# Probabilities times values in three f16 passes instead of one f32 product, and other forms for two small VectorE operations

### Which function is being tuned?

```python
xn = layernorm(x)                                   # x: 4 x 1024 x 256
q  = rope(rmsnorm(xn @ Wq + bq)); lk = rope(rmsnorm(xn @ Wlk + blk)); lv = xn @ Wlv + blv   # 16 heads of 128
ck, cv = compressed keys and values, one entry for 4 tokens (256 entries)
sc = q @ ck.T * scale, causal;  tv, ti = top_k(sc, 8)
e  = exp(tv - max(tv));  pw = e / maximum(e.sum(), 1e-9);  ctx_sparse = sum(pw * cv[ti])
pl = softmax(q @ window(lk).T * scale)              # 128 keys before and 128 own
ctx_local = pl @ window(lv)
s  = ((ctx_sparse + ctx_local) * 0.5) @ Wo + bo
g  = silu(fwht(silu(xn @ W1.T) * (xn @ W3.T)) @ W2.T)
out = x + s * g
```

### Which lines change?

The values are kept as two f16 halves: ScalarE copies the high half out of PSUM (scaled by 0.5), and VectorE subtracts it for the low half. The turned probabilities likewise: ScalarE writes the high half, VectorE subtracts in the next step of lag, and the product moves from five to six steps behind. The product becomes three f16 passes. The factor 2 of the guard is gone (the 0.5 of the values stands in for it). The guard is a reduction over pairs (sum, 1e-9) instead of a tensor_scalar, and the shift reads and writes strided views of 6 values, of which two are used. The output product's timetable moves by one step.

```diff
-LAG_EXP, LAG_SEL, LAG_SCALE, LAG_TURN, LAG_PV = 1, 2, 3, 4, 5
+LAG_EXP, LAG_SEL, LAG_SCALE, LAG_TURN, LAG_LOW, LAG_PV = 1, 2, 3, 4, 5, 6
...
-         WOUT: tuple(QT * q + 11 for q in range(QUADS - 2)) + (LAST - 3, LAST - 1)}
+         WOUT: tuple(QT * q + 12 for q in range(QUADS - 2)) + (LAST - 3, LAST - 1)}
...
-        st = sb("st", [P, 2, 10], F32)
-        nm = sb("nm", [P, 2, 2], F32)
-        den, rden = sb("den", [P, 2, 2], F32), sb("rden", [P, 4, 2], F32)
+        st = sb("st", [P, 2, 16], F32)
+        nm = sb("nm", [P, 2, 9], F32)
+        den, rden = sb("den", [P, 2, 2, 2], F32), sb("rden", [P, 4, 2], F32)
+        larger = sb("larger", [P, 2, 2], F32)
...
-        pt = sb("pt", [P, 2, W], F32)
+        pth, ptl = sb("pth", [P, 2, W], F16), sb("ptl", [P, 2, W], F16)
...
-                act.activation(vf[:, j, :, :].rearrange("p h d -> p (h d)"), bank_of(VAL, n)[:, :],
-                               ACT.Copy).then_inc(v_done, 1)
+                act.activation(vh[:, j, :, :].rearrange("p h d -> p (h d)"), bank_of(VAL, n)[:, :],
+                               ACT.Copy, scale=0.5).then_inc(v_hi, 1)
...
-                act.activation(pt[:, i, 0:cols], turned_bank(m)[:, 0:cols], ACT.Copy).then_inc(pt_ready, 1)
+                act.activation(pth[:, i, 0:cols], turned_bank(m)[:, 0:cols], ACT.Copy).then_inc(pt_hi, 1)
...
-                dve.tensor_scalar(nm[:, i, :], st[:, i, 0:9:8], 0.1 * NEG, nrq[:, q % QB, h:h + 1], ALU.max,
+                two_threes = st[:, i, :].rearrange("p (a b) -> p a b", a=2)[:, :, 0:3]
+                three_twos = nm[:, i, :].rearrange("p (a b) -> p a b", a=3)[:, :, 0:2]
+                dve.tensor_scalar(three_twos, two_threes, 0.1 * NEG, nrq[:, q % QB, h:h + 1], ALU.max,
                                   ALU.mult).then_inc(max_done, 1)
...
-                dve.tensor_scalar(den[:, i, :], den[:, i, :], DEN_MIN, 2.0, ALU.max, ALU.mult).then_inc(den_done, 1)
+                dve.tensor_reduce(larger[:, i, :], den[:, i, :, :], AX.X, ALU.max).then_inc(den_done, 1)
...
+            def values_low(n):
+
+                j = n % KT
+                dve.wait_ge(v_hi, n + 1)
+                dve.scalar_tensor_tensor(vl[:, j, :, :].rearrange("p h d -> p (h d)"), bank_of(VAL, n)[:, :], 0.5,
+                                         vh[:, j, :, :].rearrange("p h d -> p (h d)"), ALU.mult,
+                                         ALU.subtract).then_inc(v_done, 1)
+
+            def turned_low(m):
+
+                i = m % 2
+                dve.wait_ge(pt_hi, m + 1)
+                cols = (CHUNKS[split_tile(m)[2]] + 2) * P
+                dve.tensor_tensor(ptl[:, i, 0:cols], turned_bank(m)[:, 0:cols], pth[:, i, 0:cols],
+                                  ALU.subtract).then_inc(pt_ready, 1)
...
+                if 0 <= m - LAG_LOW < TILES:
+                    turned_low(m - LAG_LOW)
                 for kind, n in JOBS[m]:
                     if kind == PROJ:
                         add_bias(n)
+                    elif kind == VAL:
+                        values_low(n)
...
-                jobs = [cvf[:, n, :] for n in range(CHUNKS[t])] + [vf[:, t, h, :], vf[:, t + 1, h, :]]
+                jobs = [(cvh[:, n, :], cvl[:, n, :]) for n in range(CHUNKS[t])] + \
+                    [(vh[:, j, h, :], vl[:, j, h, :]) for j in (t, t + 1)]
                 for n, v in enumerate(jobs):
                     cols = slice(n * P, n * P + P)
-                    ins = pe.matmul(to[:, h * P:h * P + P], v, pt[:, i, cols], start=(n == 0),
-                                    stop=(n == len(jobs) - 1))
+                    ins = split_product(to[:, h * P:h * P + P], v, (pth[:, i, cols], ptl[:, i, cols]), n == 0,
+                                        n == len(jobs) - 1)
                 ins.then_inc(pv_done, 1)
...
-                ending = m - LAG_PV >= TILES - 3
+                ending = m - LAG_TURN >= TILES - 2
```

More of the change, by code:

```diff
@@ L203, in program @@
         kh, kl = sb("kh", [P, HG, KVR], F16), sb("kl", [P, HG, KVR], F16)
-        vf = sb("vf", [P, KT, HG, D], F32)
+        vh, vl = sb("vh", [P, KT, HG, D], F16), sb("vl", [P, KT, HG, D], F16)
         YB, SB, FB = 5, 2, 4
@@ L250, in program @@
         ckh, ckl = sb("ckh", [P, C], F16), sb("ckl", [P, C], F16)
-        cvf = sb("cvf", [P, C // P, D], F32)
+        cvh, cvl = sb("cvh", [P, C // P, D], F16), sb("cvl", [P, C // P, D], F16)
         sloc = sb("sloc", [P, 2, 2 * P], F32)
         marked = sb("marked", [P, 2, C], F32)
-        st = sb("st", [P, 2, 10], F32)
-        nm = sb("nm", [P, 2, 2], F32)
-        den, rden = sb("den", [P, 2, 2], F32), sb("rden", [P, 4, 2], F32)
+        st = sb("st", [P, 2, 16], F32)
+        nm = sb("nm", [P, 2, 9], F32)
+        den, rden = sb("den", [P, 2, 2, 2], F32), sb("rden", [P, 4, 2], F32)
+        larger = sb("larger", [P, 2, 2], F32)
         prob = sb("prob", [P, 4, W], F32)
-        pt = sb("pt", [P, 2, W], F32)
+        pth, ptl = sb("pth", [P, 2, W], F16), sb("ptl", [P, 2, W], F16)
         hid = sb("hid", [P, HALVES * FC, HW], F32)
@@ L305, in program @@
         set_done, tabk_ready, tabq_ready = sem("set_done"), sem("tabk_ready"), sem("tabq_ready")
+        small_set = sem("small_set")
         had_step, had_done = sem("had_step"), sem("had_done")
@@ L309, in program @@
         bv_done = sem("bv_done")
+        v_hi, cv_hi, pt_hi = sem("v_hi"), sem("cv_hi"), sem("pt_hi")
         wo_hi, wo_lo, ctx_hi, ctx_lo = sem("wo_hi"), sem("wo_lo"), sem("ctx_hi"), sem("ctx_lo")
@@ L572, in _ @@
             pool.memset(prob[:, :, :], 0.0).then_inc(set_done, 1)
+            pool.memset(st[:, :, :], 0.0).then_inc(small_set, 1)
+            pool.memset(den[:, :, :, :], DEN_MIN).then_inc(small_set, 1)
             for k in range(KC):
@@ L687, in exps @@
                                scale=rq[:, q % QB, h:h + 1])
-                act.activation(prob[:, h, C:W], sloc[:, i, :], EXP, bias=nm[:, i, 1:2],
-                               scale=rq[:, q % QB, h:h + 1], accum_out=den[:, i, 1:2]).then_inc(exp_done, 1)
+                act.activation(prob[:, h, C:W], sloc[:, i, :], EXP, bias=nm[:, i, 4:5],
+                               scale=rq[:, q % QB, h:h + 1], accum_out=den[:, i, 1, 0:1]).then_inc(exp_done, 1)
             def scale(m):
@@ L808, in compressed_values @@
                 act.wait_ge(cv_turned, 1)
-                act.activation(cvf[:, :, :], X[:, 0:C].rearrange("p (e d) -> p e d", e=ET),
-                               ACT.Copy).then_inc(cv_done, 1)
+                act.activation(cvh[:, :, :], X[:, 0:C].rearrange("p (e d) -> p e d", e=ET),
+                               ACT.Copy, scale=0.5).then_inc(cv_hi, 1)
             def plain_weights():
@@ L959, in top8 @@
                     dve.wait_ge(q_negated, q + 1)
+                if m == 0:
+                    dve.wait_ge(small_set, 2)
                 by_itself(dve)
@@ L984, in select @@
                 dve.scalar_tensor_tensor(prob[:, h, 0:ns], marked[:, i, 0:ns], 0.5 * PICKED, SC[m % 3][:, 0:ns],
-                                         ALU.is_ge, ALU.mult, accum_out=den[:, i, 0:1]).then_inc(sum_sel, 1)
+                                         ALU.is_ge, ALU.mult, accum_out=den[:, i, 0, 0:1]).then_inc(sum_sel, 1)
             def guard(m):
@@ L989, in guard @@
                 dve.wait_ge(sum_sel, m + 1)
-                dve.tensor_scalar(den[:, i, :], den[:, i, :], DEN_MIN, 2.0, ALU.max, ALU.mult).then_inc(den_done, 1)
+                dve.tensor_reduce(larger[:, i, :], den[:, i, :, :], AX.X, ALU.max).then_inc(den_done, 1)
             def factors(m):
                 dve.wait_ge(den_done, m + 1)
-                dve.reciprocal(rden[:, m % HG, :], den[:, m % 2, :]).then_inc(sel_done, 1)
+                dve.reciprocal(rden[:, m % HG, :], larger[:, m % 2, :]).then_inc(sel_done, 1)
             def row_statistics(n):
@@ L1093, in compressed_low, with compressed_values_low @@
                 dve.tensor_tensor(ckl[:, :], T[:, 0:C], ckh[:, :], ALU.subtract).then_inc(comp_done, 1)
+            def compressed_values_low():
+                dve.wait_ge(cv_hi, 1)
+                dve.scalar_tensor_tensor(cvl[:, :, :], X[:, 0:C].rearrange("p (e d) -> p e d", e=ET), 0.5, cvh[:, :, :],
+                                         ALU.mult, ALU.subtract).then_inc(cv_done, 1)
+            def values_low(n):
[10 more added lines that the diff above has]
+                                  ALU.subtract).then_inc(pt_ready, 1)
             def hidden(n):
@@ L1164, in _ @@
             compressed_low()
+            compressed_values_low()
             low(2)
```

### What does the profiler show before the change?

How to read it: one execution, slowest core, us unless ns; L and a number is a source line. 1 busy time by engine, 2 the same in 40 slices (tenths; PEclk the granted TensorE clock), 3 DMA queues, 4 the chain that set the end, 5 groups by cost and what they waited for, 6 DMA issues and landing times.

```text
span 323.0 us, 7080 instructions; the slowest of 8 cores (318.3 to 323.0 us)
## 1 busy us (share of the span) xinstructions
PE 298.5 (92%) x2202; PEld 238.7 (74%) x2202; DVE 246.8 (76%) x881; ACT 240.6 (74%) x632; POOL 210.6 (65%) x295
## 2 busy tenths in 40 slices
PE   8399978889998999999989899989999999999986
PEld 8388864657875878786768677657888777998774
DVE  0887546879997788779998999968798859776553
ACT  1245545799899798989797797978987769686660
POOL 2227524978887474649989999968877556551360
PEclk9899998999999999999999999999999999999999
DMA  6996260212300020006200200020000000000000
GB/s 145 307 318 228 67 260 1 66 35 67 94 5 3 0 68 0 17 19 229 67 2 0 69 0 31 13 91 1 0 2 3 0 2 1 3 0 19 0 19 32
DMA packets 6565, 18.45 MB, mean 57 GB/s; under 512 B 608, under 2 KB 2784, under 8 KB 6016
## 3 DMA queue, kind: packets, MB, share of 16 engines
q1 hardware_dynamic: 6528, 18.00, 18.0%
HBM read 17.48 MB, written 0.52 MB: 56 GB/s over the span
## 4 chain that ended last, share of the span: by engine, by line
PE 64%; DVE 20%; ACT 6%; issue 5%; POOL 3%; DMA 2%; DVEq 0%; POOLq 0%; ACTq 0%
PE proj L1215 23%; PE context L1302 10%; PE score L1215 7%; PE turn L1284 4%; PE proj L1427 4%; PE proj L1416 4%; DVE den L990 3%; PE proj L1252 3%; DMA wof<-x 2%; DVE ss L910 2%; DVE y L905 2%; DVE ctx_f L951 2%; DVE nm L977 1%; DVE prob L984 1%; PE proj L1391 1%
## 5 line engine op out<-in xcount | busy, mean ns | idle before, releaser
L481 POOL TENSOR_TENSOR y<-rot 128x256 f32<-128x256 f32 x36 | 26.4, 732 | 45.6 <-ACT sq L630 44.4
L759 ACT ACTIVATE pt<-turn 128x512 f32<-128x512 f32 (+1 forms) x61 | 32.9, 540 | 23.4 <-PE turn L1284 23.4
L473 POOL TENSOR_TENSOR rot<-y,tabc 128x256 f32<-128x256 f32 x36 | 26.2, 729 | 19.3 <-DVE y L905 14.9
L1302 PE MATMUL context<-pt,vf 128*128 128x128 f32 x252 | 38.4, 275 | 0.0
L688 ACT ACTIVATE prob<-sloc,nm,rq 128x256 f32<-128x256 f32 x64 | 38.2, 596 | 0.0
L500 POOL TENSOR_SCALAR prob<-prob,rden 128x256 f32<-128x256 f32 x64 | 30.9, 482 | 8.6 <-DVE rden L994 8.6
L1284 PE MATMUL turn<-cs,prob 128*128 128x128 f32 x215 | 33.6, 273 | 0.6 <-ACT pt L759 0.5
L461 POOL TENSOR_TENSOR wcl<-wst,wch 128x512 f16<-128x512 f32 x24 | 27.8, 1163 | 8.4 <-ACT wch L623 8.4
L1302 PEld LDWEIGHTS context<-pt,vf 128*128 128x128 f32 x252 | 33.2, 192 | 0.0
L1302 PE MATMUL context<-pt,cvf 128*128 128x128 f32 x190 | 32.0, 277 | 1.0 <-ACT pt L759 1.0
L1215 PE MATMUL proj<-wch,xnh 128*128 128x512 f16 x80 | 30.8, 385 | 1.5 <-DVE y L905 0.8
(11 more groups left out here) (182 smaller groups left out, 907.6 us busy)
## 6 DMA issues: line engine op xcount, KB each, us to landing
wst<-wqkv SPq DMA_DIRECT2D x12, 512.0 KB, 3.8
qkb_in<-qkb SPq DMA_DIRECT2D x8, 256.0 KB, 3.2
wof<-wo SPq DMA_DIRECT2D x1, 2048.0 KB, 8.2
stage<-w1t SPq DMA_DIRECT2D x1, 1024.0 KB, 15.5
stage<-w3t SPq DMA_DIRECT2D x1, 1024.0 KB, 17.0
stage<-w2t SPq DMA_DIRECT2D x1, 1024.0 KB, 6.5
wof<-x SPq DMA_DIRECT2D x1, 640.0 KB, 7.0
w2f<-tables SPq DMA_DIRECT2D x1, 528.0 KB, 12.9
```

The costliest lines, as they stand in the source:

```text
L759: act.activation(pt[:, i, 0:cols], turned_bank(m)[:, 0:cols], ACT.Copy).then_inc(pt_ready, 1)
L1302: ins = pe.matmul(to[:, h * P:h * P + P], v, pt[:, i, cols], start=(n == 0), stop=(n == len(jobs) - 1))
```

### How long did it take before?

| engine | busy us | share of the span | instructions |
|---|---|---|---|
| TensorE (PE) | 298.5 | 92% | 2202 |
| its weight loads (PEld) | 238.7 | 74% | 2202 |
| VectorE (DVE) | 246.8 | 76% | 881 |
| ScalarE (ACT) | 240.6 | 74% | 632 |
| GpSimd (POOL) | 210.6 | 65% | 295 |

### Did it help?

The kernel now needs 8.8% more time.

The changed kernel takes 353.86 us (median of 4 runs, 353.17 to 355.04) against 325.22 us (4 runs) before: a ratio of 1.0884, 95% interval 1.0864 to 1.0904, or 28.6 us slower. The profiled execution took 355.04 us.

What follows compares the result with a forecast made beforehand. TensorE was taken to bound the attention loop, VectorE close behind: 325 - 12 (passes) + 6 (waiting steps) + 1 (lag) = 320, less 1 to 2 us for shorter forms, gives 318.5 us, range 309 to 330.

Steps and rivals of the forecast that it cites:

- TensorE bounds the loop, and three f16 passes take 12 us off it: Attention loop: TensorE is the bound; 224 products of probabilities and values save 0.055 us each, 12 us in all.
- nearly all of it on the path: Products of probabilities and values: nearly all of the 12 us taken off TensorE was to shorten the kernel's time.
- Guard and shift get shorter by 0.5 us a tile, which gives 1 to 2 us: VectorE's guard and shift: 64 x 0.5 = 32 us less work, saving 1 to 2 us of waits on VectorE.
- VectorE grows by 22 us in all: VectorE's load: added subtractions less the shorter guard and shift, net from 247 to 269 us of about 320.
- The ring: Turn, scores, VectorE's step, turn again: 3.5 us for wide tiles, 2.7 narrow; 0.1 us on 64 steps, 6 us.
- The case named as the strongest way to the other side: Same cycle of turn, scores and VectorE's step binds most steps: 0.3 us each, 19 us, about 331 us; slower 0.26.
- One more step of lag costs 1 us at the end: Pipeline's end: the product of probabilities and values, one step further behind, adds about 1 us.

### Why was the prediction wrong?

It forecast 318.5 us; the kernel takes 353.86. The main cause of the measured outcome is the place of one operation in VectorE's list. The one PSUM bank of the turned probabilities is freed by the subtraction for their low half, and that stood behind VectorE's work on the newest scores; so TensorE's next turn could not begin until VectorE had worked through its list up to there, the newest scores included, and TensorE's scores came behind that turn. In the trace the turn waits 28.0 us for it, in 30 waits. With the same subtraction put at the head of VectorE's step the kernel takes 331.76 us. With nothing but a wait for the same place in VectorE's list (the end of the shift of the newest scores) added to the kernel before, no operation more, it takes 352.14 instead of 324.96 us. No other single step of the change is worth more than 10 us.

Step by step:

- **TensorE bounds the loop, and three f16 passes take 12 us off it: right in the price, half in the time.** A product takes 0.17 us instead of 0.22, as forecast (the 0.06 us had been read off a product of the mask in bf16; those in f16 came out the same). By the section "Wait — 56ns, not 53.3ns?" of the page "TensorE: Matmul & The Clock Gate" of the Trainium skill, matmuls of 128 columns start 55.6 ns apart at 2.4 GHz; the trace agrees, with 152.98, 153.03, 153.09 and 153.15 us for four in a row. But "nearly all of it on the path" failed: with the three passes alone the kernel took 319.16 us, 6.0 us less. TensorE's busy time fell by 9.3 us there, 3 less than forecast, and its idle time grew by 4.2.
- **Guard and shift get shorter by 0.5 us a tile, which gives 1 to 2 us: right in both numbers, with luck in the reason.** They fell from 451 and 403 ns to 151 and 199, VectorE's busy time by 30.7 us, and the kernel with these forms alone took 323.7 us, 1.3 us less. The reason given was that the reciprocal, with two values too, takes 151 ns. But an old shift that no GpSimd instruction overlapped took only 207 ns (19 of 64); the other 45 took 523 on average. Nearly all that the new forms removed is the delay beside GpSimd, which the forecast did not name.
- **VectorE grows by 22 us in all: too high by a third, and it mattered little.** Busy time went from 246.8 to 261.2 us, by 14. The durations of the rows do add up to about what was forecast, but the records of successive operations overlap (the subtraction lasts 0.68 us in its record and holds the chain for 0.61). Without the 64 subtractions for the probabilities, 39.4 us by their records, the kernel took 328.06 us; with them, early in the step, 331.76.
- **The ring costs 0.1 us a step: this is the step that failed.** The ring was seen, with turn, scores, VectorE's step and the subtraction in it, and put at 3.5 us for wide tiles against a step of 3.6. For a round with nothing else in it that size holds: the one from 221.99 to 225.64 us took 3.65 us. What it left out is every other job that stands in the ring because the lists run in order: TensorE's projections, and VectorE's biases, sums of squares, low halves and the feed-forward product, the last behind ScalarE's gate. The chain of work that ended last shows it: one round from 105.46 to 116.82 us, 11.4 us for two tiles, with 3.1 us of TensorE's projections in it and 4.8 us from the gate to the turn, of which the subtraction is 0.61. Up to 170 us, where these gates stand, the turn waited 15.9 of its 28.0 us. That these jobs make the difference is read from the chain; no run took them out. The cost is 27.2 us, or 0.42 a tile (from the run with the wait alone), where 6 us, 0.1 a tile, were put down. The case named as the strongest way to the other side, 0.3 us a step and 331 us, had the mechanism and still too small a size.
- **One more step of lag costs 1 us at the end: wrong by nine.** With the low half of the probabilities left out the kernel took 328.06 us at six steps of lag and 318.26 us at five. The lag moved GpSimd's subtraction for the contexts (1.16 us) in front of its scaling of the keys, and TensorE's wait for that scaling was 14.5 us instead of 4.1. Issued a step later, behind the scaling, the subtraction only moved the wait: 8.1 us ahead of the output product, 5.5 us for the keys, and 331.07 us.

Put in a row: 325.2 - 7.1 (passes and forms, from the run with the product five steps behind and no low half of the probabilities) + 9.8 (lag) + 3.7 (the subtraction, early) + 22.1 (its place) = 353.7. That this meets the 353.86 measured is no check of its own, since each part is the difference of one run and the next. The check is the wait added to the kernel before: 27.2 us, against 3.7 + 22.1 = 25.8. The time lies 35.4 us above the forecast; some 20 of them are the ring, 9 the lag, and 6 what the passes did not give. Of these 6, some 3 are missing in TensorE's busy time already; which engine takes the rest stays open.

### What carries over to other kernels?

When an operation joins those that must read a buffer before it is free, find its place in its engine's list and add up everything ahead of it there, with what that waits for in turn; the time of the operation itself says little (3.7 of 25.8 us here). In a pipeline of lags, moving one stage by a step also moves what other engines derive from it: write down, for each engine, what stands ahead of the operation that the bound engine waits for. A wait added to the unchanged kernel is a cheap test of such an order, before any of the work is written.

### What did the runs show of the hardware?

TensorE's granted clock was lower where it waited, which the forecast left out. In the kernel after it was 0.83 from 100 to 110 us, in a stretch where TensorE had stood for 2.13 us ahead of the turn at 105.46. The turn before that wait, at 100.44, took 0.61 us for the same four records, this one 1.09; the f16 matmuls of 128 columns right behind it start 0.11 us apart (the 1.2 GHz level of the two), those from 111.80 us on 0.055 apart (2.4 GHz), with the same instructions:

```profile
105.46 1.09 PE L1320 MATMUL turn<-cs,prob 128*128 128x128 f32 x4 [2.13 <-DVE ptl L1123]
106.34 0.31 PE L1251 MATMUL score<-ckh,qh 128*128 128x128 f16 x1
106.45 0.31 PE L1251 MATMUL score<-ckl,qh 128*128 128x128 f16 x1
...
111.80 0.22 PE L1251 MATMUL context<-pth,cvh 128*128 128x128 f16 x1
111.86 0.22 PE L1251 MATMUL context<-ptl,cvh 128*128 128x128 f16 x1
```

The same section of "TensorE: Matmul & The Clock Gate" in the Trainium skill has 106.7 ns for such matmuls while the array is cold; the trace agrees. Over the span the clock of the slowest core was 0.966, against 0.989 before. An estimate from these two: at two levels, half of (1 - clock) x 2 x span is lost where TensorE is busy, so at most 12.0 us against 3.6, up to 8 us of the 29. TensorE's busy time says the same for equal work: 2426 matmul records take 297.3 us in the kernel after and 287.4 without the low half of the probabilities, and the 2202 of the kernel before take 298.5 us, and 304.9 with the added wait. The clock went with TensorE's idle time: on the profiled core it stood at 0.970 with the wait alone in the kernel before, at 0.974 with the subtraction early and at 0.984 without it. No run parts the clock from the waits, so its share is inside the 27.2 us and not beside them.

The shift before took 200 to 1770 ns, and the long ones stood beside GpSimd. Of its 64 records, the 19 that no GpSimd instruction overlaps take 207 ns on average and 210 at most; the 45 others 523. For the guard it is 163 ns against 577. In the timeline of the kernel before, 150 to 156 us, an operation on two values a partition takes 1.08 us and ends just behind GpSimd's, which began with it:

```profile
154.64 1.08 DVE L977 TENSOR_SCALAR nm<-st,nrq 128x2 f32<-128x2 f32 x1
154.65 1.04 POOL L489 TENSOR_TENSOR y<-y,rk 128x512 f32<-128x512 f32 x1
```

In the new form the 64 shifts take 194 to 212 ns, though GpSimd instructions overlap 42 of them, and the guard as a reduction 151 ns. The page "GPSIMD Engine Reference" of the Trainium skill, section "1. Specifications", has GpSimd's SBUF interfaces shared with VectorE, with contention for VectorE instructions in a 2-port mode or with two SBUF inputs; the rows fit that, and the form with six strided values no longer shows it. In which mode the old form ran, no row shows.
